# Cross attention and FFN on one core: reordered transfers, a last group in halves, and the division by the softmax sum moved behind the regrouping

## The chip, the cores and the metric

The kernel runs on one core of one Trainium2 chip. The metric is the device time of one execution in microseconds, lower is better. All times here are of this one core.

## The reference

There are 64 sequences of 64 tokens with 128 features, and as many context tokens. What is computed:

```
q  = layernorm(x) @ Wq.T + bq          16 heads of 8 features
k  = ctx @ Wk.T + bk ;  v = ctx @ Wv.T + bv
a  = softmax(where(mask, -inf, q k^T * 8**-0.5)), 0 where masked
x1 = x + a v
h  = relu(layernorm(x1) @ w1.T + b1)    512 features, rounded to a float with 4 exponent and 3 mantissa bits
y  = x1 + round(h @ round(w2).T + b2)   rounded to 5 exponent and 10 mantissa bits
```

Both masks come as inputs: one over query and key positions, one over the tokens of each sequence.

## The kernel before

**Tiling.** The 64 sequences are 8 groups (NG) of 8. A group is 512 tokens (GT), held as 4 pairs of sequences, so that a tile of 128 partitions is one pair. A group is handled in 8 steps (CH); the main loop runs over t, with group i = t // 8 and step n = t % 8. Each engine has its own copy of this loop, an order written by hand, and semaphores tie them together. Every engine works in the order of its list, and a wait holds all that is behind it.

**Stages of a group.** (1) VectorE: statistics (L454), variance (L461) and normalization (L468) of x; GpSimd makes the inverse deviation (L298, L300). TensorE transposes the result (L673) and projects queries (L678), keys (L661) and values (L690) in float32. ScalarE takes the high half precision part (L343, L354, L367), VectorE the rest (L474, L504), so that later products run in two or three half precision terms. (2) SP copies the parts into k_stack and q_stack (three buffers each), rows 64 and up, by DMA: one issue of the key mask (km), two of the high part and one of the low part. The other rows of these buffers are filled once with constants ("fills": L317 on GpSimd, L346 on ScalarE, L550 and L556 on VectorE; fill_values, L562). (3) scores_for_max (L704): the scores of a chunk, 10 chunks ahead of the loop (LEAD), whose row maxima VectorE takes (L482). After the 8th chunk of a group they are negated (L492 to L499), transposed (L717), copied by ScalarE (L375) and put in q_stack by DMA (load_max_rows). (4) scores (L731): scores less maximum. ScalarE takes two exponentials (L393 in float32, L396 in half precision), GpSimd the difference p_lo (low_probs, L325). (5) weighted_values (L750), two steps behind: three terms into ps_pv. Each head has 9 columns (VC), 8 of values and one that sums the probabilities. (6) VectorE, attention_out, once for each pair of sequences, at steps 4 and 6 of the group and 0 and 2 of the next: p_sum (L516), p_inv (L519), the product with p_inv out of PSUM into attn_q (L521). (7) regroup(g, two): four DMAs bring the rows of two pairs from head order to token order, attn_q to attn. VectorE adds them to x (add_attention, L530), and takes the statistics for the FFN. (8) transposes (n = 7 of the next group), FFN up in four parts (L760, ScalarE h_q L381), FFN down (L768, L772), ScalarE's copy (L387), VectorE's last add (add_ffn, L535) and SP's store_y.

**Order around the change.** SP is one queue. In pass i it runs load_keys(i+2), regroup(i-1, 1), load_queries(i+2), load_max_rows(i+1), regroup(i, 0), store_y(i-2), then the loads of x and ctx for group i+5. TensorE's last items of a group, at n = 7, are the transposes of the FFN of group i-1, weighted_values of chunk t-2, and keys(i+3), which waits until VectorE has read the bank of values(i+2) (L504). In TensorE's list `keep_busy(count)` issues matmuls without use (L651). GpSimd's list ahead of the loop ends with the fill of k_stack[2], L316 to L319; inverse_deviation(2, 0) is run at t = 0, behind low_probs(0). LAST is 80, so that 16 more steps without scores finish groups 6 and 7.

## Time and profile before

| what | value |
|---|---|
| three runs, us | 257.49, 261.24, 262.52 |
| median, us | 261.24 |
| profiled execution, its own time, us | 263.03 |
| its span (first to last instruction), us | 261.1 |
| mean granted TensorE clock, of full speed | 0.791 |
| instructions | 7898 |

The page and all rows are of the one profiled execution. PE is TensorE (PEld its weight loads), DVE VectorE, ACT ScalarE, POOL GpSimd, SP the queue that issues nearly all DMAs (SPq its issues). L and a number is a line of the kernel. In a row of a timeline, [2.46 <-DMA q_stack<-q_lo] says that the engine sat idle for 2.46 us until that transfer landed. An idle engine that nobody waits for costs nothing.

### The profile page before, as it was taken

What the parts mean: (1) busy time and instruction counts of PE and PEld (TensorE: products, weight loads), DVE (VectorE), ACT (ScalarE), POOL (GpSimd) and SP (SyncE); (2) the same over time, 40 slices, a digit from 0 to 9 for tenths busy, and PEclk for the clock granted to TensorE, in tenths of its full rate; (3) what the DMA queues carried; (4) which work ended last, traced back from release to release, by engine and by line L of the source; (5) the groups of instructions that cost most, each with busy time, mean ns of one, the idle gap of its engine ahead of it and who ended that gap; (6) DMA issues with size and microseconds to landing.
All of it is one profiled execution on the core that took longest, in us unless ns stands there. A gap on an engine that the chain in (4) does not pass through costs nothing.

```text
span 261.1 us, 7898 instructions
## 1 busy us (share of the span) xinstructions
PE 189.7 (73%) x3255; PEld 126.4 (48%) x3255; DVE 173.7 (67%) x447; ACT 141.3 (54%) x229; POOL 108.0 (41%) x108
## 2 busy tenths in 40 slices
PE   7732976369398489949957996699489759657392
PEld 2311552248367357735655675368366535532231
DVE  4879396597967967896758777795576773571401
ACT  4650172327468438745963786397458648803231
POOL 1796000516438514752545365254435535730100
PEclk9995577559869659977996899599759858958959
DMA  6440006302042131200430042113111011001011
GB/s 228 134 142 0 3 7 204 124 23 63 10 137 68 48 109 62 84 21 7 151 111 24 15 120 68 25 43 102 46 28 52 14 25 54 23 10 50 10 43 40
DMA packets 20683, 16.50 MB, mean 63 GB/s; under 512 B 10652, under 2 KB 17448, under 8 KB 20648
## 3 DMA queue, kind: packets, MB, share of 16 engines
q1 hardware_dynamic: 20264, 15.79, 19.9%
q8 instruction: 26, 0.43, 0.6%
q10 hardware_dynamic: 384, 0.21, 0.3%
q14 instruction: 9, 0.07, 0.1%
HBM read 5.11 MB, written 2.10 MB: 28 GB/s over the span
## 4 chain that ended last, share of the span: by engine, by line
DVE 29%; PE 22%; issue 18%; SPq 10%; POOL 9%; DMA 8%; ACT 2%; POOLq 1%; DVEq 0%
SPq L195 10%; DVE normed L468 7%; DVE row_max L482 6%; PE ps_c L760 5%; POOL p_lo L325 4%; PE ps_a L661 4%; DMA attn<-attn_q 4%; DMA q_stack<-q_lo 3%; PE ps_c L673 3%; DVE stats L454 3%; POOL k_stack L317 3%; DVE p_inv L519 2%; DVE x_all L530 2%; PE ps_s L704 2%; PE ps_s L731 2%
## 5 line engine op out<-in xcount | busy, mean ns | idle before, releaser
L325 POOL TENSOR_TENSOR p_lo<-probs,p_hi 128x512 f16<-128x512 f32 x64 | 74.4, 1165 | 104.4 <-ACT p_hi L396 104.4
L482 DVE TENSOR_REDUCE row_max<-ps_s 128x8 f32<-128x512 f32 x64 | 43.3, 683 | 15.1 <-PE ps_s L704 14.5
L393 ACT ACTIVATE probs<-ps_s 128x512 f32<-128x512 f32 x64 | 38.2, 596 | 10.5 <-PE ps_s L731 9.2
L704 PE MATMUL ps_s<-k_stack,q_stack 96*64 96x64 f16 x1024 | 30.6, 211 | 16.3 <-DMA q_stack<-q_lo 15.9
L468 DVE TENSOR_SCALAR normed<-x_all,mean_var,rstd 128x128 f32<-128x128 f32 x64 | 31.8, 558 | 12.5 <-POOL rstd L300 12.5
L760 PE MATMUL ps_c<-normed_t,weights_sb 128*128 128x512 f32 x58 | 37.6, 734 | 2.2 <-ACT h_q L381 1.7
L396 ACT ACTIVATE p_hi<-ps_s 128x512 f16<-128x512 f32 x64 | 37.9, 592 | 0.0
L704 PEld LDWEIGHTS ps_s<-k_stack,q_stack 96*64 96x64 f16 x1024 | 25.1, 126 | 20.7 <-DMA q_stack<-q_lo 17.2
L731 PE MATMUL ps_s<-q_stack,k_stack 98*64 98x64 f16 x1024 | 31.5, 210 | 2.1 <-DMA q_stack<-max_rows 2.1
L731 PEld LDWEIGHTS ps_s<-q_stack,k_stack 98*64 98x64 f16 x1024 | 24.0, 122 | 13.7 <-issue 8.6
L381 ACT ACTIVATE h_q<-ps_c,weights_sb 128x512 fp8e4<-128x512 f32 x29 | 19.9, 687 | 15.4 <-PE ps_c L760 15.0
L750 PE MATMUL ps_pv<-v_hi,p_hi 128*128 128x36 f16 x256 | 27.7, 186 | 0.0
L750 PEld LDWEIGHTS ps_pv<-v_hi,p_hi 128*128 128x128 f16 x256 | 23.1, 102 | 9.1 <-issue 7.4
L750 PEld LDWEIGHTS ps_pv<-v_lo,p_hi 128*128 128x128 f16 x256 | 22.3, 102 | 10.3 <-issue 9.7
L750 PE MATMUL ps_pv<-v_lo,p_hi 128*128 128x36 f16 x256 | 26.9, 182 | 0.0
L750 PE MATMUL ps_pv<-v_hi,p_lo 128*128 128x36 f16 x256 | 26.9, 182 | 0.0
L673 PE MATMUL ps_c<-first_sb,normed 128*128 128x128 f32 x32 | 8.5, 416 | 21.1 <-DVE normed L468 21.1
L750 PEld LDWEIGHTS ps_pv<-v_hi,p_lo 128*128 128x128 f16 x256 | 21.5, 99 | 0.0
L298 POOL TENSOR_SCALAR var_eps<-mean_var 128x4 f32<-128x4 f32 x16 | 5.1, 322 | 30.0 <-DVE mean_var L461 29.9
L530 DVE TENSOR_TENSOR x_all<-x_all,attn 128x256 f32<-128x256 f32 x16 | 8.2, 512 | 13.7 <-DMA attn<-attn_q 13.6
L300 POOL TENSOR_TENSOR rstd<-var_eps,minus_half 128x4 f32<-128x4 f32 x16 | 16.6, 1038 | 1.3
L454 DVE BATCH_NORM_STATS2 stats<-x_all 128x6 f32<-128x128 f32 x64 | 14.7, 282 | 3.5 <-DMA x_all<-in_x 2.9
(77 smaller groups left out, 287.0 us busy)
## 6 DMA issues: line engine op xcount, KB each, us to landing
x_all<-in_x SPq DMA_DIRECT2D x8, 256.0 KB, 3.7
ctx_all<-in_ctx_t SPq DMA_DIRECT2D x8, 256.0 KB, 3.9
k_stack<-k_hi SPq DMA_DIRECT2D x16, 128.0 KB
q_stack<-q_hi SPq DMA_DIRECT2D x16, 128.0 KB
attn<-attn_q SPq DMA_DIRECT2D x64, 32.0 KB, 1.9
out<-x_all SPq DMA_DIRECT2D x8, 256.0 KB, 2.1
k_stack<-k_lo SPq DMA_DIRECT2D x8, 128.0 KB
q_stack<-q_lo SPq DMA_DIRECT2D x8, 128.0 KB
```

The source lines that it names most:

```text
L195: sp.dma_start(dst, src).then_inc(signal, 16)
L325: nc.gpsimd.tensor_tensor(p_lo[:, c % 4], probs[:, c % 2], p_hi[:, c % 4], ALU.subtract).then_inc(p_lo_done, 1)
L381: nc.scalar.activation(h_q[:, c], ps, ACT.Relu, bias=b1_sb[:, c:c + 1], saturate=False).then_inc(h_done, 1)
L393: nc.scalar.activation(probs[:, c % 2], ps_s2[:, c % 2], ACT.Exp, scale=HD ** -0.5).then_inc(p_done, 1)
L396: nc.scalar.activation(p_hi[:, c % 4], ps_s2[:, c % 2], ACT.Exp, scale=HD ** -0.5).then_inc(p_hi_done, 1)
L454: nc.vector.bn_stats(stats[n][:, j], x_tile(g, j)).then_inc(bn_done[n], 1)
L468: last = nc.vector.tensor_scalar(normed[n][:, j], x_tile(g, j), mean_var[n][:, j, 0:1], rstd[n][:, j:j + 1], ALU.subtract, ALU.mult)
L482: nc.vector.tensor_reduce(row_max[:, n // 2, 8 * (n % 2):8 * (n % 2) + 8], ps_s1[:, n % 2].rearrange("p (h k) -> p h k", h=8), AX_X, ALU.m ...
L704: last = nc.tensor.matmul(part(ps_s1, half)[:, n % 2, h * S:(h + 1) * S], q_stack[g % STACKS][0:S1_ROWS, 8 * (n % 2) + h, tokens], k_stack ...
L731: last = nc.tensor.matmul(part(ps_s2, half)[:, n % 2, h * S:(h + 1) * S], k_stack[g % STACKS][0:S2_ROWS, head, tokens], q_stack[g % STACKS ...
L750: last = nc.tensor.matmul(out_cols, p[:, c % 4, u * 128:(u + 1) * 128], v[g % STACKS][:, j * HP + pair].rearrange("p b h c -> p (b h c)"), ...
L760: nc.tensor.matmul(ps, w1_sb[:, c * 128:(c + 1) * 128], normed_t[1][:], start=True, stop=True).then_inc(f1_ps, 1)
```

## The change

- **The division.** attention_out moves from VectorE to ScalarE and becomes one copy of 128x288 from ps_pv to attn_q, sums included. attn_q and attn grow by the 9th column (288 bytes per piece for 256). VectorE's add_attention now does p_sum, p_inv and the product (into attn_scaled), once for each two pairs, ahead of the add. attn_in becomes two semaphores.
- **SP's order.** In pass i: load_keys(i+2), store_y(i-3), regroup(i-1, 1), load_queries(i+2), loads of x and ctx, load_max_rows(i+1), regroup(i, 0). Ahead of the loop load_keys(1) moves behind load_max_rows(0).
- **Fills.** GpSimd no longer fills k_stack[2]: ScalarE fills 8 of its heads in two parts, VectorE 8 (fill_half_keys). ScalarE's fill of k_stack[1] is cut in parts. GpSimd runs inverse_deviation(2, 0) ahead of its loop.
- **TensorE.** keep_busy(8) twice becomes 18 and 12. weighted_values goes ahead of the FFN's transposes. For group 6 the FFN's up matmuls use two banks in turn.
- **End.** The loop stops at 64 steps. What follows is written out: group 6 finishes as a whole, group 7 (LG) in two halves of 256 tokens with banks of their own; two of the four DMAs of regroup(7, 1) are issued by ScalarE's queue.

The diff, cut to its core:

```diff
+HT = GT // 2
+LG = NG - 1
...
-            return (ps_a[:], ps_s1[:, 0], ps_s1[:, 1], ps_c[:])[c] if g == NG - 1 else ps_c[:]
-
-        LAST = NC + 2 * CH
+            return ps_a[:] if g == NG - 2 and c % 2 == 1 else ps_c[:]
+
+        def last_up_bank(half, c):
+
+            return ((ps_s1[:, 1], ps_a, ps_s2[:, 0], ps_s1[:, 0]),
+                    (ps_a, ps_s2[:, 0], ps_s1[:, 0], ps_c))[half][c][:, 0:HT]
+
+        def last_down_bank(half):
+
+            return (ps_s1[:, 1], ps_a)[half][:, 0:HT]
+
+        def last_transposed_bank(half):
+
+            return (ps_s1[:, 0], ps_c)[half][:, 0:HT]
...
-                    sp.wait_ge(k_set[g], 2)
+                    sp.wait_ge(k_set[g], (2, 3, 3)[g])
...
-            def regroup(g, two):
+            def regroup(g, two, both=range(2)):
                 sp.wait_ge(attn_q_done, PAIRS * g + 2 * two + 2)
                 if g > 0:
-                    sp.wait_ge(x1_done, 2 * (g - 1) + two + 1)
-                for heads in range(2):
+                    sp.wait_ge(scaled_done, 2 * (g - 1) + two + 1)
+                for heads in both:
                     for half in range(2):
-                        load(part(attn, half)[:, two, :, heads * S:(heads + 1) * S],
-                             part(attn_q, heads)[:, two, :, 2 * half + heads], attn_in)
+                        load(part(attn, half)[:, two, :, heads * HP * VC:(heads + 1) * HP * VC],
+                             part(attn_q, heads)[:, two, :, 2 * half + heads], attn_in[two])
...
+            def store_last(half):
+                sp.wait_ge(y_done, NG + half)
+                tiles = slice(LG * PAIRS + 2 * half, LG * PAIRS + 2 * half + 2)
+                load(out[:, tiles], x_all[:, tiles], y_out)
...
             load_ctx(2)
-            load_keys(1)
             load_x(3)
             load_ctx(3)
             load_max_rows(0)
+            load_keys(1)
             load_queries(1)
             load_x(4)
             load_ctx(4)
 
-            for i in range(NG + 2):
+            for i in range(NG):
                 if group(i + 2):
                     load_keys(i + 2)
+                if group(i - 3):
+                    store_y(i - 3)
                 if group(i - 1):
                     regroup(i - 1, 1)
                 if group(i + 2):
                     load_queries(i + 2)
-                if group(i + 1):
-                    load_max_rows(i + 1)
-                if group(i):
-                    regroup(i, 0)
-                if group(i - 2):
-                    store_y(i - 2)
                 if group(i + 5):
                     load_x(i + 5)
                     load_ctx(i + 5)
-            sp.wait_ge(y_out, 16 * NG)
+                if group(i + 1):
+                    load_max_rows(i + 1)
+                regroup(i, 0)
+            store_y(LG - 2)
+            regroup(LG, 1, range(1))
+            store_y(LG - 1)
+            store_last(0)
+            store_last(1)
+            sp.wait_ge(y_out, 16 * (NG + 1))
...
-            pool.wait_ge(halves_in, 16)
-            for half in range(2):
-                nc.gpsimd.tensor_copy(k_stack[2][:, half * HP:(half + 1) * HP].rearrange("p h (b s) -> p (h b) s", s=S),
-                                      halves_sb[:, 128 + S:128 + 2 * S].unsqueeze(1)
-                                      .broadcast_to([128, HP * 2 * PAIRS, S])).then_inc(k_set[2], 1)
+            inverse_deviation(2, 0)
...
+            for half in range(2):
+                pool.wait_ge(mv_done[1], PAIRS * LG + 2 * (half + 1))
+                if half == 0:
+                    pool.wait_ge(normed_done[1], LG)
+                nc.gpsimd.tensor_scalar(var_eps[1][:, 2 * half:2 * half + 2], mean_var[1][:, 2 * half:2 * half + 2, 1], EPS,
+                                        None, ALU.add).then_inc(var_done[1], 1)
+                pool.wait_ge(var_done[1], NG + half)
+                nc.gpsimd.tensor_tensor(rstd[1][:, 2 * half:2 * half + 2], var_eps[1][:, 2 * half:2 * half + 2],
+                                        minus_half[:, 0:2], ALU.pow).then_inc(rstd_done[1], 1)
...
+            def last_hidden(half, c):
+                act.wait_ge(f1_ps, 4 * (LG + half) + c + 1)
+                act.wait_ge(f2_ps, LG)
+                nc.scalar.activation(h_q[:, c, half * HT:half * HT + HT], last_up_bank(half, c), ACT.Relu,
+                                     bias=b1_sb[:, c:c + 1], saturate=False).then_inc(h_done, 1)
...
+            def attention_out(g, j):
+                act.wait_ge(pv_ps, 2 * (PAIRS * g + j + 1))
+                if g > 0 and j % 2 == 0:
+                    act.wait_ge(attn_in[j // 2], 64 * g)
+                nc.scalar.copy(attn_q[:, j // 2, j % 2].rearrange("p b (h c) -> p b h c", c=VC),
+                               ps_pv[:, j % 2, 0:HP * 4 * VC].rearrange("p (h b c) -> p b h c", b=4, c=VC)).then_inc(attn_q_done, 1)
...
+            fill_keys(1, HP, HP + 4)
             normed_out(1, 0, ps_a)
+            values_high(0)
             queries_high(1)
-            values_high(0)
-            fill_keys(1, HP, H)
+            fill_keys(1, HP + 4, H)
+            fill_keys(2, 0, 4)
             max_rows_out(0)
             values_high(1)
-            for t in range(LAST):
+            fill_keys(2, 4, HP)
+            for t in range(NC):
...
+                if group(i) and n == 4:
+                    attention_out(i, 0)
+                if group(i) and n == 6:
+                    attention_out(i, 1)
+                if group(i - 1) and n == 0:
+                    attention_out(i - 1, 2)
+                if group(i - 1) and n == 2:
+                    attention_out(i - 1, 3)
...
+            attention_out(LG, 2)
+            hidden(LG - 1, 0, up_bank(LG - 1, 0))
+            attention_out(LG, 3)
+            act.wait_ge(attn_q_done, PAIRS * NG)
+            act.wait_ge(scaled_done, 2 * LG)
+            for half in range(2):
+                act.dma_start(part(attn, half)[:, 1, :, HP * VC:2 * HP * VC],
+                              part(attn_q, 1)[:, 1, :, 2 * half + 1]).then_inc(attn_in[1], 16)
+            for c in range(1, 4):
+                hidden(LG - 1, c, up_bank(LG - 1, c))
+            ffn_out(LG - 1)
+            for half in range(2):
+                last_normed_out(half)
+                for c in range(4):
+                    last_hidden(half, c)
+                last_ffn_out(half)
...
-            def attention_out(g, j):
-                done = PAIRS * g + j + 1
-                dve.wait_ge(pv_ps, 2 * done)
-                if g > 0 and j % 2 == 0:
-                    dve.wait_ge(attn_in, 64 * (2 * (g - 1) + j // 2 + 1))
-                products = ps_pv[:, j % 2, 0:HP * 4 * VC].rearrange("p (h b c) -> p h b c", b=4, c=VC)
-                nc.vector.tensor_scalar(p_sum[:], products[:, :, :, HD].rearrange("p h b -> p (h b)"), 1e-30, None,
-                                        ALU.max).then_inc(sum_done, 1)
+            def add_attention(g, two):
+                done = 2 * g + two + 1
+                products = attn[:, two].rearrange("p j (h c) -> p (j h) c", c=VC)
+                dve.wait_ge(attn_in[two], 64 * (g + 1))
+                nc.vector.tensor_scalar(p_sum[:], products[:, :, HD], 1e-30, None, ALU.max).then_inc(sum_done, 1)
                 dve.wait_ge(sum_done, done)
                 nc.vector.reciprocal(p_inv[:], p_sum[:]).then_inc(inv_done, 1)
                 dve.wait_ge(inv_done, done)
-                nc.vector.tensor_tensor(
-                    attn_q[:, j // 2, j % 2].rearrange("p b (h d) -> p b h d", d=HD),
-                    products[:, :, :, 0:HD].rearrange("p h b d -> p b h d"),
-                    p_inv[:].rearrange("p (h b) -> p b h", b=4).unsqueeze(3).broadcast_to([128, 4, HP, HD]),
-                    ALU.mult).then_inc(attn_q_done, 1)
-
-            def add_attention(g, two):
-                dve.wait_ge(attn_in, 64 * (2 * g + two + 1))
+                nc.vector.tensor_tensor(attn_scaled[:], products[:, :, 0:HD],
+                                        p_inv[:].unsqueeze(2).broadcast_to([128, 2 * H, HD]),
+                                        ALU.mult).then_inc(scaled_done, 1)
+                dve.wait_ge(scaled_done, done)
                 xs = x_all[:, g * PAIRS + 2 * two:g * PAIRS + 2 * two + 2]
-                nc.vector.tensor_tensor(xs, xs, attn[:, two], ALU.add).then_inc(x1_done, 1)
+                nc.vector.tensor_tensor(xs, xs, attn_scaled[:].rearrange("p (j h) d -> p j (h d)", j=2),
+                                        ALU.add).then_inc(x1_done, 1)
...
-            fill_values(1)
             values_low(0)
             norm_stats(2, 0, range(PAIRS))
             norm_variance(2, 0)
+            fill_values(1)
+            norm_apply(2, 0)
             values_low(1)
-            norm_apply(2, 0)
-            for t in range(LAST):
+            fill_half_keys(2, HP)
+            for t in range(NC):
...
-                if group(i) and n == 4:
-                    attention_out(i, 0)
-                if group(i) and n == 6:
-                    attention_out(i, 1)
                 if group(i - 1) and n == 0:
-                    attention_out(i - 1, 2)
                     add_attention(i - 1, 0)
                     norm_stats(i - 1, 1, (0, 1))
-                if group(i - 1) and n == 2:
-                    attention_out(i - 1, 3)
...
+            add_attention(LG, 0)
+            last_stats(0)
+            last_variance(0)
+            add_ffn(LG - 2)
+            last_apply(0)
+            add_attention(LG, 1)
+            last_stats(1)
+            last_variance(1)
+            add_ffn(LG - 1)
+            last_apply(1)
+            add_last_ffn(0)
+            add_last_ffn(1)
...
+                elif c >= 2:
+                    pe.wait_ge(h_done, 4 * g + c - 1)
...
+            def last_transposes(half):
+                pe.wait_ge(normed_done[1], NG + half)
+                if half == 1:
+                    pe.wait_ge(ffn16_done, LG)
+                bank = last_transposed_bank(half)
...
+            def last_down(half):
+                pe.wait_ge(h_done, 4 * (NG + half))
...
-            keep_busy(8)
+            keep_busy(18)
...
-            keep_busy(8)
-            for t in range(LAST):
+            keep_busy(12)
+            for t in range(NC):
...
+                if t >= 2:
+                    weighted_values(t - 2)
                 if group(i - 1) and n == 7:
                     transpose_normed(i - 1, 1, ps_c)
-                if 0 <= t - 2 < NC:
-                    weighted_values(t - 2)
                 if group(i + 3) and n == 7:
                     keys(i + 3)
+
+            weighted_values(NC - 2)
+            ffn_up(LG - 1, 0, up_bank(LG - 1, 0))
+            weighted_values(NC - 1)
+            for c in range(1, 4):
+                ffn_up(LG - 1, c, up_bank(LG - 1, c))
+            ffn_down(LG - 1)
+            last_transposes(0)
+            for c in range(4):
+                last_up(0, c)
+            last_down(0)
+            keep_busy(6)
+            last_transposes(1)
+            for c in range(4):
+                last_up(1, c)
+            last_down(1)
...
```

## Rows read from the trace of the kernel before

**Rows 1.** The page, part 1: busy us (share of span), instructions.

```profile
PE 189.7 (73%) x3255; PEld 126.4 (48%) x3255; DVE 173.7 (67%) x447; ACT 141.3 (54%) x229; POOL 108.0 (41%) x108
```

**Rows 2.** Windows by stage: length, busy of five engines, granted clock, DMA share, GB/s.

```profile
0.00:44.65 44.65, 28.88 (x206) 14.18 (x206) 32.03 (x62) 19.02 (x16) 16.50 (x16) 0.77 0.31 100
44.65:73.12 28.47, 17.32 (x383) 12.19 (x384) 20.88 (x43) 12.32 (x22) 11.61 (x12) 0.71 0.21 61
73.12:169.18 96.06, 77.69 (x1584) 56.48 (x1584) 73.67 (x214) 61.05 (x107) 46.75 (x48) 0.82 0.24 71
169.18:191.85 22.67, 18.24 (x401) 13.94 (x400) 15.23 (x42) 15.78 (x28) 10.61 (x10) 0.88 0.19 58
191.85:213.32 21.47, 16.51 (x356) 12.27 (x353) 14.59 (x37) 13.06 (x24) 10.89 (x10) 0.74 0.12 33
213.32:225.80 12.48, 12.13 (x224) 8.12 (x222) 7.24 (x23) 10.18 (x19) 5.78 (x5) 0.86 0.12 35
225.80:261.10 35.30, 18.93 (x110) 9.25 (x110) 10.06 (x28) 9.85 (x16) 5.89 (x7) 0.76 0.09 30
```

**Rows 3.** Timelines by engine, 0 to 55 us: start, length, instruction, [idle before <-releaser].

```profile
16.56 7.13 POOL L317 COPY k_stack<-halves_sb 128x4096 f16<-128x4096 f16 x2
...
16.71 7.58 DVE L468 TENSOR_SCALAR normed<-x_all,mean_var,rstd 128x128 f32<-128x128 f32 x4 [1.27 <-POOL rstd L300]
...
33.32 3.60 ACT L346 COPY k_stack<-halves_sb 128x4096 f16<-128x4096 f16 x1
...
35.55 0.22 DVE L499 TENSOR_TENSOR neg_max<-shifted,neg_max 128x64 f16<-128x64 f32 x1
...
36.35 2.28 DVE L550 COPY q_stack<-halves_sb 128x8192 f16<-128x8192 f16 x1
...
48.88 1.87 DVE L468 TENSOR_SCALAR normed<-x_all,mean_var,rstd 128x128 f32<-128x128 f32 x4 [5.45 <-POOL rstd L300]
...
53.71 0.75 DVE L474 SCALAR_TENSOR_TENSOR k_lo<-ps_a,first_sb,k_hi 128x512 f16<-128x512 f32 x1
```

**Rows 4.** Groups by line and shape: busy us, mean ns, idle before.

```profile
L521 DVE TENSOR_TENSOR attn_q<-ps_pv,p_inv 128x256 f32<-128x256 f32 x32 | 13.6, 424 | 1.1
...
L519 DVE RECIPROCAL p_inv<-p_sum 128x32 f32<-128x32 f32 x32 | 11.3, 353 | 1.1
...
L516 DVE TENSOR_SCALAR p_sum<-ps_pv 128x32 f32<-128x32 f32 x32 | 5.8, 181 | 10.7 <-PE ps_pv L750 10.7
...
L387 ACT CAST ffn<-ps_c 128x512 f16<-128x512 f32 x8 | 4.7, 585 | 5.8 <-PE ps_c L772 5.8
```

**Rows 5.** The tile attn: instructions that read or write it, ns min/median/max.

```profile
L530 DVE TENSOR_TENSOR x_all<-x_all,attn x16: 414/424/1262, 76.2 to 243.0; 128x256 f32<-128x256 f32 x16
```

**Rows 6.** Timelines of SP, DVE and PE in group 4.

```profile
150.31 0.35 SPq L195 DMA_DIRECT2D out<-x_all  x1
...
153.46 3.41 SPq L195 DMA_DIRECT2D attn<-attn_q  x4
...
158.31 0.61 SPq L195 DMA_DIRECT2D q_stack<-q_lo  x1
...
158.21 1.00 DVE L530 TENSOR_TENSOR x_all<-x_all,attn 128x256 f32<-128x256 f32 x1 [1.95 <-DMA attn<-attn_q]
...
161.28 1.08 DVE L468 TENSOR_SCALAR normed<-x_all,mean_var,rstd 128x128 f32<-128x128 f32 x4
...
163.82 1.99 DVE L468 TENSOR_SCALAR normed<-x_all,mean_var,rstd 128x128 f32<-128x128 f32 x4
165.73 1.39 DVE L504 TENSOR_TENSOR v_lo<-ps_a,v_hi 64x512 f16<-64x512 f32 x2
...
161.35 0.44 PE L704 MATMUL ps_s<-k_stack,q_stack 96*64 96x64 f16 x16 [2.46 <-DMA q_stack<-q_lo]
```

**Rows 7.** Timelines of SP and DVE behind the last scores.

```profile
239.11 2.55 SPq L195 DMA_DIRECT2D attn<-attn_q  x4
...
242.98 0.42 DVE L530 TENSOR_TENSOR x_all<-x_all,attn 128x256 f32<-128x256 f32 x1 [3.89 <-DMA attn<-attn_q]
```

85 lines of the change are left out of this document (63 added, 22 removed).

## Prediction

> **What bounds the kernel now.** I read the page's busy shares first [rows 1]: no engine is above 73%, so no engine's total work is the bound; the order in which they wait for each other is. I then cut the span by windows whose edges are the first matmul of L731 of a group [rows 2]: 44.65 us before the first one (head), 28.47 for group 0, 96.06 for groups 1 to 4 (24.0 each), 22.67, 21.47 and 12.48 for groups 5 to 7, and 35.30 behind that (tail). In the window of groups 1 to 4 TensorE is busy 77.7 of 96.1 us, VectorE 73.7, ScalarE 61.1, GpSimd 46.8. A fifth to a third is idle on each. Three places hold most of the idle time.
>
> The head [rows 3]: GpSimd fills k_stack[2] from 16.56 for 7.13 us. VectorE's four L468 instructions start at 16.71 and take 7.58 us, although four of them take 1.08 us elsewhere [rows 6]. They end when the fill ends. Later the same L468 of group 2 sits idle 5.45 us for GpSimd's rstd, which GpSimd runs only behind its first low_probs, and that waits for the first exponential. The long stretch ends with L474 at 53.71 + 0.75 = 54.46, which lets TensorE transpose group 2.
>
> The end of each group [rows 6], in group 4, which runs from 144.35 to 169.18: SP's store of y is issued at 150.31, behind add_ffn, and only behind it the km, k_hi and k_lo issues of the next loop pass, then four regroup issues at 153.46 (3.41 us), then q_hi, and q_lo at 158.31. TensorE waits 2.46 us for q_lo, until 161.35, and VectorE waits 1.95 us for the regrouped rows, until 158.21. Behind that, L468 for the FFN runs from 163.82 to 165.81, L504 follows, and keys(i+3) waits for L504, ahead of the next group's scores.
>
> The tail [rows 7]: one chain of full-width steps, regroup (issued at 239.11), add at 242.98, then statistics, transposes, FFN up and down, and the last add, to the end at 261.1.
>
> **Head, edit by edit.** The fill leaves GpSimd: k_stack[2] is filled by two ScalarE copies of 4 heads each and one VectorE copy of 8 heads. L468 of group 1 then ends at 16.71 + 1.08 = 17.8 instead of 24.29: 6.5 us. The maxima of group 0 follow. Before they need 24.29 to 35.77 (35.55 + 0.22, the end of L499). The 10 added heat matmuls fit the wait for q_stack ahead of the first scores; without that cover they would cost some 2 us. With less idling TensorE's clock, 0.77 of full on average in the head [rows 2], should be nearer its upper level, so I take 9 us of shift at L499, bounded by 6.5 (stage unchanged) and 10. So L499 ends at 26.8. VectorE's list behind it is q_lo 0.75, queries fill 2.28, v_lo 1.4, statistics and variance 1.3, values fill 0.9: to 33.4. Now rstd follows at once (1.3, since no low_probs stands ahead), L468 1.1, v_lo 1.4, the half fill of k_stack[2] some 1.2, queries fill 2.28, values fill 0.9, k_lo 0.75: 42.3 instead of 54.46. The sum is -12; the two DMA moves (max_rows ahead of load_keys(1)) let the first exponential start before this and cost nothing. ScalarE's filling is as long as before plus 1.8 + 1.8 (half of 3.60 each [rows 3]), and ends near 36, still ahead of VectorE. I take **-12.5**, between -10 and -14.5. Group 0 after that loses two attention_out on VectorE (below) ahead of v_lo, which gates keys(3): **-2** (-1 to -2.5).
>
> **The product on ScalarE.** VectorE loses 32 times p_sum, p_inv and the product, 181 + 353 + 424 ns [rows 4], and gets 16 times the same three over the regrouped rows: p_sum and p_inv have 32 columns as before, the new product 256 as before. That is 16 x 0.96 = 15.3 us less busy time, about 1 us per group on the path (the one at n = 6 goes; the one at n = 4 is replaced by the divide). ScalarE gets 32 copies of 128x288 out of PSUM. The trace has none. The nearest row is L387, 585 ns for 128x512 from PSUM; in proportion to the columns it is 0.33, whole it is 0.59. I take 0.42, four per group, 1.7 us. The far upper bound is the strided fill at 3.60 us [rows 3]. Busy ScalarE goes from 61.05/4 = 15.3 to 17.0 per group of 24. In steps 0 and 2 it idles before h_q, in step 4 before ffn16, in step 6 before max_rows, so at 0.42 the queue behind (h_q, exponentials) hardly moves. Group 7 has no such gaps: 10.2 busy in 12.48, plus 1.7; there I charge **+0.5** (0 to +1.5).
>
> The Trainium skill (ScalarE's row in the table of "VectorE: DVE Perf Modes", section on the TRN2 errata) prices a PSUM read at 172 cycles plus one per column at 1.2 GHz: by it the copy would be an estimated 0.38 us, and the sum would stay.
>
> **SP's order.** load_keys(i+2) no longer stands behind the store; the store of group i-3 stands behind it, and VectorE has made that y at about 5.9 us of the group. Then regroup(i-1, 1), whose copy ScalarE has done at about 6.8; four issues take 2.6 and the last lands 1.9 behind its issue (as from 239.11 + 3 x 0.65 to 242.98 [rows 7]), so 10.7 us into the group, where VectorE's step 4 arrives at 10.9. Before it was 158.21 - 144.35 = 13.9. q_lo is issued at 10.8 and lands 3.0 later (158.31 to 161.35), at 13.8, and TensorE's step 6 asks at 14.5: **the 2.46 us wait goes**. Moved behind regroup are x and ctx (2 issues, 0.9 us) ahead of max_rows; these are not asked for until the next group, and cost nothing. If they did, max_rows would be late by 0.9.
>
> What is late next is VectorE. From 10.9: p_sum, p_inv, divide, add 1.6; statistics 0.5; a maximum 0.7; negate 0.8; variance 0.3; L468 for group i+3 1.1; a maximum 0.7; L468 for the FFN 1.1 to 2.0; L504 1.4. That ends at 19.1 to 20.0, and keys at 1.1 to 2.1 gives 20.2 to 22.1. I take 21.5 against 24.0: four groups **-10** (-6 to -15.5). TensorE's transposes now stand behind weighted values, so these 0.4 us are under the wait. Group 5 has no keys and no L468 for i+3 behind: **-3.5** (-2 to -5), since its own wait for q_lo, of the same kind, goes. Group 6 has no scores ahead; only the cold start of its first steps goes: **-2** (0 to -4).
>
> **Tail.** Two halves replace the full-width last group, and regroup(7, 1) is issued by two engines: 4 issues become 2 and 2, 1.3 us earlier. FFN of group 6 uses two banks, so its up matmuls no longer wait for each h_q. I walk it: transposes(6) done at the same time or 0.4 later; FFN of 6 done 10 us behind it; half 0 passes 5 us (copy, four ups of 256 columns, four h_q, down), half 1 another 5.5 with 6 heat matmuls ahead of it (1.3 at full clock, nothing else to do at that time), then add and store, 2.5. That ends at 255.5 where now 261.1: **-5.5** (-3 to -7). Without the halves the chain from 242.98 would start 1.3 earlier only.
>
> Sum: -12.5 - 2 - 10 - 3.5 - 2 + 0.5 - 5.5 = -35. The profiled execution took 263.03 us (span 261.1 and 1.9 around it), so **228 us**. The median of three runs is 261.24, 0.7% below that execution; I don't subtract this, since terms so large are more often too large than too small. Bounds summed: -23 to -48, 240 to 215.
>
> **Rivals.**
> 1. *The divide collides with GpSimd.* L530, with both inputs in SBUF, takes 414 to 1262 ns [rows 5], while the old product, with one input in PSUM, has a mean of 424. L468 too takes 1.99 instead of 1.08 when p_lo runs [rows 6]. The new product reads attn and p_inv, both in SBUF. If it is always caught: 0.84 more at step 4 on the path of groups 1 to 6, 5 us: **233**. Against it: L530's median is 424, so most are not caught.
> The Trainium skill says the same ("SBUF — State Buffer", section Who interferes with whom): a VectorE instruction with two SBUF inputs contends with a GpSimd instruction that reads SBUF, and one waits for the other's whole length. By that rule the product moves from the free kind to the contended kind; the spread of L530 agrees.
> 2. *The head's wait stays.* If L468's 7.58 us were not GpSimd's fill but something else, or the first exponentials now wait for the ScalarE fills, 6.5 us come back: **234.5**. For it: only the coincidence of ends speaks for the fill. Against it: L468 had started at 16.71, so nothing it waits for was missing.
> 3. *The clock stays high.* With stalls of 2 to 4 us gone, keys and transposes run short, and each group needs 20.2: 5 less in groups 1 to 4, 3 in groups 5 and 6, 2 in the tail: **218**. For it: clocks of 0.82 and 0.88 in the middle [rows 2] have headroom. Against it: VectorE's chain is not TensorE's.
> 4. *ScalarE becomes the bound: slower.* Place: the copy at the head of ScalarE's in-order queue, with h_q, q_hi and the next exponentials behind it. With c per copy a group needs 15.3 + 4c. Head and tail give 18 us, 2.2 per group, so it decides from 15.3 + 4c = 26.2, c = 2.7. At 3.0 a group takes 27.3, 8 x 3.3 - 18 = +8: **271**. For it: the strided fill at 3.60 [rows 3]. Against it: that has 4096 columns.
>
> **Chances.** Forecast 0.55, rival 1 0.15, rival 2 0.12, rival 3 0.13, rival 4 and anything near its threshold 0.05. Range 216 to 242: rival 3 at its middle and the unfavourable bounds are inside. A measurement of this kernel tells about 2% from no change; within 2% is 256 to 268, and only rival 4 reaches it: 0.02, and 0.03 for slower.
>
> **What would show it.** Right: L468 of group 1 at 1.1 us; k_lo of group 2 ready near 42; no wait of L704 for q_lo above 1 us in groups 1 to 5; group period near 21.5; the largest idle before TensorE at the group's end put down to L468 or L504; the copy near 0.42; the tail behind the last scores near 30. Wrong: ScalarE over 85% busy with h_q or exponentials late, waits for attn growing at step 4, the first scores later than 36, or a period above 23.

## The result and the profile after

| | before | after |
|---|---|---|
| median, us | 261.88 | 243.00 (241.59 to 246.45) |
| profiled execution, us | 263.03 | 242.33 |
| its span, us | 261.1 | 240.3 |
| mean granted TensorE clock | 0.791 | 0.836 |

The ratio is 0.9351, with a 95% interval from 0.9164 to 0.9537; it leaves out executions that fell in a slower state of the chip (246.45 is one), and so isn't the quotient of the two medians. The change takes 19 us off; forecast were 33 to 35, and 243.0 lies just above the range of 216 to 242.

The page's first part answers to [rows 1]: ScalarE is busy 12 us longer, VectorE only 3 us less, though 32 sums, reciprocals and products have become 16 (15 us, [rows 4]): other instructions have grown, p_sum from a mean of 181 ns out of PSUM to 583 ns out of SBUF.

```profile
PE 189.0 (79%) x3284; PEld 125.3 (52%) x3284; DVE 170.6 (71%) x401; ACT 153.7 (64%) x270; POOL 105.3 (44%) x108
```

The windows by stage, cut as in [rows 2] at the first matmul of the scores (L835): head, group 0, groups 1 to 4, then group 4 alone, groups 5, 6, 7, tail.

```profile
0.00:32.74 32.74, 26.66 (x219) 12.88 (x219) 24.11 (x60) 19.67 (x17) 10.15 (x16) 0.95 0.38 124
32.74:60.71 27.97, 18.13 (x385) 12.71 (x384) 23.46 (x40) 16.05 (x27) 13.08 (x11) 0.72 0.32 95
...
60.71:155.65 94.94, 80.54 (x1585) 56.20 (x1584) 76.70 (x190) 64.65 (x123) 47.42 (x48) 0.81 0.24 68
131.13:155.65 24.52, 20.64 (x404) 14.05 (x403) 19.02 (x48) 16.98 (x32) 11.72 (x12) 0.85 0.21 59
155.65:177.44 21.79, 18.33 (x401) 13.61 (x400) 16.69 (x35) 16.39 (x31) 10.56 (x10) 0.89 0.21 62
177.44:198.75 21.31, 15.96 (x354) 11.58 (x353) 13.59 (x32) 14.14 (x27) 11.00 (x10) 0.82 0.12 32
198.75:211.34 12.59, 12.10 (x222) 8.03 (x221) 4.65 (x11) 11.11 (x22) 6.03 (x5) 0.86 0.14 38
211.34:240.30 28.96, 17.32 (x125) 10.26 (x125) 11.35 (x35) 11.64 (x25) 7.09 (x9) 0.87 0.13 38
```

| stage | forecast | measured |
|---|---|---|
| head | -12.5 | 44.65 to 32.74: -11.9 |
| group 0 | -2 | -0.5 |
| groups 1 to 4 | -10 | 96.06 to 94.94: -1.1 |
| group 5, group 6 | -3.5, -2 | -0.9, -0.2 |
| group 7 | +0.5 | +0.1 |
| tail | -5.5 | 35.30 to 28.96: -6.3 |

Head and tail came as forecast. The loop hardly moved: 2.2 us in groups 1 to 6 for 15.5. That is nearly the whole miss (1.5 us more are group 0's). Group 4 shows it. VectorE's timeline, from the arrival of the regrouped rows:

```profile
143.69 0.19 DVE L593 TENSOR_SCALAR p_sum<-attn 128x32 f32<-128x32 f32 x1 [0.68 <-DMA attn<-attn_q]
143.91 0.35 DVE L595 RECIPROCAL p_inv<-p_sum 128x32 f32<-128x32 f32 x1
144.30 0.88 DVE L597 TENSOR_TENSOR attn_scaled<-attn,p_inv 128x256 f32<-128x256 f32 x1
145.21 0.42 DVE L602 TENSOR_TENSOR x_all<-x_all,attn_scaled 128x256 f32<-128x256 f32 x1
...
147.93 1.09 DVE L547 TENSOR_SCALAR normed<-x_all,mean_var,rstd 128x128 f32<-128x128 f32 x4
148.93 0.69 DVE L561 TENSOR_REDUCE row_max<-ps_s 128x8 f32<-128x512 f32 x1
149.56 2.72 DVE L547 TENSOR_SCALAR normed<-x_all,mean_var,rstd 128x128 f32<-128x128 f32 x4
152.20 1.39 DVE L583 TENSOR_TENSOR v_lo<-ps_a,v_hi 64x512 f16<-64x512 f32 x2
```

GpSimd's timeline at the same time:

```profile
148.41 1.04 POOL L326 TENSOR_TENSOR rstd<-var_eps,minus_half 128x4 f32<-128x4 f32 x1
149.42 2.26 POOL L347 TENSOR_TENSOR p_lo<-probs,p_hi 128x512 f16<-128x512 f32 x2
```

SP's and TensorE's timelines:

```profile
137.99 0.35 SPq L212 DMA_DIRECT2D out<-x_all  x1
138.66 2.62 SPq L212 DMA_DIRECT2D attn<-attn_q  x4
```

```profile
152.34 1.12 PE L777 MATMUL ps_c<-first_sb,normed 128*128 128x128 f32 x4 [2.97 <-DVE normed L547]
153.64 2.08 PE L765 MATMUL ps_a<-ctx_all,first_sb 128*128 128x512 f32 x2 [0.19 <-DVE v_lo L583]
```

Read against [rows 6]: SP issues the regroup 7.5 us into the group (before 9.1), and TensorE's 2.46 us for q_lo are gone. But the FFN's normalization took 1.99 us and now takes 2.72: it begins 0.14 us behind the moment at which GpSimd starts two p_lo without a gap, and ends 0.6 us behind them (152.28 against 151.68). TensorE stands 2.97 us for it, and its clock in the stretch behind that wait is half of full speed, 1.2 GHz (the columns are those of the stages; the clock is the third number from the end):

```profile
152.30:155.70 3.40, 3.17 (x8) 1.27 (x10) 1.97 (x3) 0.58 (x1) 0.00 (x0) 0.50 0.20 37
```

Over the whole span, TensorE's waits (us in total, times, longest):

```profile
PE ps_c L777 <- DVE normed L547: 20.0, 7, 3.6
...
PE ps_s L808 <- DMA q_stack<-q_lo: 2.9, 4, 1.6
```

In the kernel before these two were 21.1 us in 8 times and 15.9 in 6. The wait for q_lo is taken away as forecast; the one for the normalization has grown from 2.6 to 2.9 us a time. And in groups 1 to 4 TensorE is busy 80.5 us for 77.7 with the same matmuls: part of what it no longer waits, it now needs to run them.

### The profile page after: what moved, and what is told of

Same layout as the page of the kernel before. It is cut to its first block, busy times and chain, and to the rows that moved or that the text cites. A ratio compares the mean times of both kernels' runs of the same rounds, so it can differ in the third digit from the quotient of the medians.

```text
span 240.3 us, 7958 instructions
## 1 busy us (share of the span) xinstructions
PE 189.0 (79%) x3284; PEld 125.3 (52%) x3284; DVE 170.6 (71%) x401; ACT 153.7 (64%) x270; POOL 105.3 (44%) x108
## 3 DMA queue, kind: packets, MB, share of 16 engines
q1 hardware_dynamic: 20120, 15.98, 22.5%
## 4 chain that ended last, share of the span: by engine, by line
DVE 38%; PE 28%; issue 10%; POOL 7%; DMA 5%; ACT 5%; SPq 3%; ACTq 1%; POOLq 0%; DVEq 0%
DVE normed L547 11%; PE ps_c L866 8%; DVE row_max L561 6%; PE ps_a L765 4%; DMA attn<-attn_q 4%; POOL p_lo L347 4%; DVE v_lo L583 4%; PE ps_s L835 3%; SPq L212 3%; PE ps_s L808 3%; DVE stats L533 2%; DVE q_stack L649 2%; POOL rstd L326 2%; DVE x_all L602 2%; DVE attn_scaled L597 2%
## 5 line engine op out<-in xcount | busy, mean ns | idle before, releaser
L347 POOL TENSOR_TENSOR p_lo<-probs,p_hi 128x512 f16<-128x512 f32 x64 | 77.3, 1211 | 80.7 <-ACT p_hi L448 80.3
L866 PE MATMUL ps_c<-normed_t,weights_sb 128*128 128x512 f32 x52 | 35.4, 768 | 0.7 <-ACT normed_t L388 0.3
L547 DVE TENSOR_SCALAR normed<-x_all,mean_var,rstd 128x128 f32<-128x128 f32 x60 | 29.0, 544 | 7.8 <-POOL rstd L326 7.8
L808 PE MATMUL ps_s<-k_stack,q_stack 96*64 96x64 f16 x1024 | 29.6, 207 | 4.4 <-DMA q_stack<-q_lo 2.9
L835 PE MATMUL ps_s<-q_stack,k_stack 98*64 98x64 f16 x1024 | 31.1, 209 | 0.0
L835 PEld LDWEIGHTS ps_s<-q_stack,k_stack 98*64 98x64 f16 x1024 | 23.7, 121 | 11.7 <-issue 8.2
L854 PEld LDWEIGHTS ps_pv<-v_hi,p_hi 128*128 128x128 f16 x256 | 22.5, 100 | 10.5 <-issue 8.1
L808 PEld LDWEIGHTS ps_s<-k_stack,q_stack 96*64 96x64 f16 x1024 | 24.0, 122 | 7.5 <-DMA q_stack<-q_lo 3.7
L854 PEld LDWEIGHTS ps_pv<-v_lo,p_hi 128*128 128x128 f16 x256 | 21.8, 100 | 10.5 <-issue 10.2
L854 PE MATMUL ps_pv<-v_lo,p_hi 128*128 128x36 f16 x256 | 26.6, 181 | 0.0
L411 ACT ACTIVATE h_q<-ps_c,weights_sb 128x512 fp8e4<-128x512 f32 x26 | 17.9, 688 | 10.0 <-PE ps_c L866 10.0
L777 PE MATMUL ps_c<-first_sb,normed 128*128 128x128 f32 x28 | 7.8, 434 | 20.0 <-DVE normed L547 20.0
L593 DVE TENSOR_SCALAR p_sum<-attn 128x32 f32<-128x32 f32 x16 | 9.3, 583 | 14.0 <-DMA attn<-attn_q 13.9
L388 ACT COPY normed_t<-ps_c 128x512 f32<-128x512 f32 x7 | 4.1, 585 | 23.1 <-PE ps_c L777 23.1
L755 PE MATMUL ps_s<-heat 128*128 128x512 f16 x59 | 17.2, 437 | 1.4 <-DVE heat L675 1.4
```

The source lines that it names most:

```text
L347: nc.gpsimd.tensor_tensor(p_lo[:, c % 4], probs[:, c % 2], p_hi[:, c % 4], ALU.subtract).then_inc(p_lo_done, 1)
L411: nc.scalar.activation(h_q[:, c], ps, ACT.Relu, bias=b1_sb[:, c:c + 1], saturate=False).then_inc(h_done, 1)
L547: last = nc.vector.tensor_scalar(normed[n][:, j], x_tile(g, j), mean_var[n][:, j, 0:1], rstd[n][:, j:j + 1], ALU.subtract, ALU.mult)
L755: nc.tensor.matmul(ps_s2[:, 1], heat[:, 0:128], heat[:], start=True, stop=True)
L808: last = nc.tensor.matmul(part(ps_s1, half)[:, n % 2, h * S:(h + 1) * S], q_stack[g % STACKS][0:S1_ROWS, 8 * (n % 2) + h, tokens], k_stack ...
L835: last = nc.tensor.matmul(part(ps_s2, half)[:, n % 2, h * S:(h + 1) * S], k_stack[g % STACKS][0:S2_ROWS, head, tokens], q_stack[g % STACKS ...
```

## Experiments

"Period" is the distance between the first exponentials of two groups; in the changed kernel groups 1 to 6 have 22.1, 24.3, 24.0, 24.5, 21.8 and 21.3, in the kernel before 22.4, 23.8, 25.0, 24.8, 22.7 and 21.5. Theory A: VectorE is held by GpSimd's p_lo while it normalizes. Theory B: TensorE's low clock sets the period. Theory C: it is SP's order, with which the rows land late. "Heat" are matmuls without use. The ratios are against the kernel before, which ran beside each (its median there was 260.37 to 262.64). The differences below are between medians; the changed kernel's own executions spread from 241.59 to 246.45, so one of under 3 us against it is not clear. The periods of a profile vary too: e8 and e12 have the changed kernel's code up to group 7, and 23.4 and 22.9 in group 2 for its 24.3.

| kernel | median, us | ratio, 95% interval |
|---|---|---|
| e1 p_lo held | 235.11 | 0.8967, 0.8914 to 0.9020 |
| e17 before, p_lo held | 256.65 | 0.9776, 0.9722 to 0.9829 |
| e3 division on VectorE | 245.38 | 0.9360, 0.9307 to 0.9412 |
| e9 e3, p_lo held | 237.91 | 0.9118, 0.9077 to 0.9159 |
| e4 SP's order back | 249.93 | 0.9542, 0.9478 to 0.9606 |
| e5 fill on GpSimd | 249.77 | 0.9558, 0.9493 to 0.9624 |
| e2 VectorE's order moved | 241.22 | 0.9225, 0.9145 to 0.9306 |
| e7 e1 and e2 | 233.49 | 0.8942, 0.8888 to 0.8996 |
| e11 e1, v_lo early | 237.56 | 0.9062, 0.8975 to 0.9149 |
| e6 10 heat | 238.43 | 0.9079, 0.9023 to 0.9135 |
| e10 e7, 4 heat | 232.86 | 0.8909, 0.8835 to 0.8983 |
| e13 e11, 10 heat | 234.08 | 0.8955, 0.8886 to 0.9025 |
| e14 e1, 4 heat | 232.37 | 0.8860, 0.8803 to 0.8917 |
| e19 e14, store behind regroup | 221.84 | 0.8472, 0.8369 to 0.8574 |
| e15 e19, copy early | 220.86 | 0.8418, 0.8364 to 0.8472 |
| e18 store behind, copy early | 240.54 | 0.9189, 0.9090 to 0.9288 |
| e12 tail not staggered | 246.87 | 0.9428, 0.9342 to 0.9514 |
| e8 no heat in the tail | 242.64 | 0.9107, 0.9018 to 0.9196 |

### e1: p_lo waits for the normalization

```diff
 for t in range(NC):          # GpSimd
     i, n = t // CH, t % CH
+    if group(i - 1) and n == 6:
+        pool.wait_ge(normed_done[1], i)
     low_probs(t)
```

> The changed kernel, but GpSimd waits ahead of low_probs of step 6 until VectorE has normalized for the FFN (L547), so that no p_lo runs beside it. Theory A (each group's end waits for VectorE, which is held by p_lo during L547: 2.7 us for four instructions that take 1.1 alone): L547 of the FFN falls to 1.1 us, TensorE's wait ahead of its transposes from 2.8 to about 1.2, groups 1 to 7 get 1.6 us shorter each, the kernel comes to about 231 us against 242. Theory B (the low clock of TensorE behind the stall sets the length): 0 to 3 us faster, since a stall of over 1 us remains. Theory C (transfers in SP's queue come too late): no change. If p_lo of steps 6 and 7 then comes too late for the exponentials, it is slower than the changed kernel.

Measured 235.11, 7.9 us less than the changed kernel. In group 4 (VectorE, then GpSimd, then TensorE):

```profile
145.53 1.11 DVE L549 TENSOR_SCALAR normed<-x_all,mean_var,rstd 128x128 f32<-128x128 f32 x4
```

```profile
146.72 2.27 POOL L347 TENSOR_TENSOR p_lo<-probs,p_hi 128x512 f16<-128x512 f32 x2 [1.30 <-DVE normed L549]
```

```profile
146.69 1.11 PE L779 MATMUL ps_c<-first_sb,normed 128*128 128x128 f32 x4 [1.36 <-DVE normed L549]
```

The normalization falls from 2.72 to 1.11, TensorE's wait from 2.97 to 1.36, each by 1.6. The period of groups 2 to 4 is 22.1 to 22.5. The collision is a cause, with its price shown, but neither theory A's 231 nor the forecast period of 21.5 is reached.

### e17: the same wait in the kernel before

> The kernel before with the one wait of e1: GpSimd's p_lo of step 6 stands behind the FFN's normalization. This asks how much of e1's 8 us is the collision's own price, which the kernel before paid too (its normalization took 1.99 us in group 4 rather than 1.1), and how much the change gains once it is gone. If the collision was new with the change (theory A as first stated), the kernel before gains 0 to 2 us: 259 to 261, and the change is then worth 24 to 26 us without it. If the kernel before paid it as well, it gains 4 to 8 us: 253 to 257, and the loop of the change is worth little in either arrangement.

Measured 256.65, 5.3 less than the kernel before beside it (261.98). So the kernel before paid most of the price too, and "new with the change" falls. Of its first seven normalizations for the FFN two take 1.11 us, three 1.94 to 2.06 and the last two 2.82 and 2.72; the changed kernel's take 2.70 to 2.85 in all seven. Without the collision the change takes 256.65 to 235.11, 21.5 us; with it, 19. That the change made it dearer, by 2.6 us, is not clear of the spread.

### e3 and e9: the division back on VectorE

```diff
-                if group(i) and n == 4:         # ScalarE: the copies
-                    attention_out(i, 0)
...
+                if group(i) and n == 4:         # VectorE: p_sum, p_inv, product, as before
+                    attention_out(i, 0)
...
-            nc.vector.tensor_tensor(attn_scaled[:], products[:, :, 0:HD], ...)
```

All four copies go back and the pieces have 256 columns again; e9 adds e1's wait.

> The changed kernel with the division back on VectorE out of PSUM and the old widths, all else as changed. My prediction's step (1 us per group off VectorE's path by the move to ScalarE): 8 us slower than the changed kernel, about 250. Theory A (what the move saved is given back by the collision of the new p_sum and product, which read SBUF, with p_lo, and by L547 meeting p_lo): within 2 us of the changed kernel, 240 to 244.

> e3 (maximum of the sum, reciprocal and product on VectorE straight out of PSUM as in the kernel before, 245.4 us) and e1's wait of GpSimd together. If the product on ScalarE and the division after the regroup were worth nothing in the loop only because the collision with GpSimd's p_lo took their gain back (theory A), then with the collision away the difference between this kernel and e1 (235.1 us) is larger than that of e3 and the changed kernel (2.4 us): 5 to 8 us, so 240 to 243. If VectorE's work for the division is hidden in either arrangement, the difference is 1 to 3 us: 236 to 238.

Measured 245.38 and 237.91: 2.4 and 2.8 us more than the changed kernel and e1; only the second is clear of the spread, and 245.38 lies between e3's two expectations. e3's periods in groups 2 to 4 are those of the changed kernel (24.2, 24.2, 24.0); it is longer in group 0 (26.7 for 25.5) and behind the first exponential of group 7 (42.4 for 40.9). In group 4 the add behind the landing and the FFN's normalization of e3:

```profile
145.38 0.81 DVE L591 TENSOR_TENSOR x_all<-x_all,attn 128x256 f32<-128x256 f32 x1 [0.36 <-DMA attn<-attn_q]
...
151.00 2.03 DVE L529 TENSOR_SCALAR normed<-x_all,mean_var,rstd 128x128 f32<-128x128 f32 x4
```

The normalization takes 2.03, not 2.72: the product of step 6 stands ahead of it, and the first of the two p_lo (149.95 to 151.11) has passed meanwhile. So the move costs 0.7 us in the normalization. But with p_lo held (e9) it is worth about as little, so that is not what hides its gain. From the landing of the rows to the start of this normalization VectorE takes 5.87 us in the changed kernel (143.69 to 149.56), 5.62 in e3 (145.38 to 151.00) and 5.61 in the kernel before (158.21 to 163.82, [rows 6]): the sum, reciprocal and product that the change adds behind the landing (1.5 us) outweigh the ones that it takes from step 6 (0.95). With the division ahead of the regroup, those of step 4 ran before the rows were there.

### e4: SP's order back

```diff
-                if group(i - 3):
-                    store_y(i - 3)
                 if group(i - 1):
                     regroup(i - 1, 1)
...
                 regroup(i, 0)
+                if group(i - 2):
+                    store_y(i - 2)
+                loads of x and ctx of group i + 5
```

> The changed kernel with SP's order in the loop as before (store of group i-2 and loads last, ahead of the next group's keys). Theory C (SP's order carries the loop): the waits for q_lo of 2.5 to 3.5 us come back in groups 1 to 5 and the kernel is 8 us or more slower than the changed one, 250. Theory A (the wait for q_lo only stood in front of the wait for VectorE): the waits come back, but the groups get at most 1 us longer, 242 to 247.

Measured 249.93, 6.9 more. Groups 3 and 4 have 27.4 and 26.6, and TensorE waits for q_lo as in the kernel before:

```profile
PE ps_s L807 <- DMA q_stack<-q_lo: 15.3, 7, 4.8
```

The measured time is where theory C puts it. So SP's order does what the prediction said: it takes the wait for q_lo off, and is worth about 7 us.

### e5: the fill back on GpSimd

```diff
+            for half in range(2):               # GpSimd, ahead of inverse_deviation(2, 0)
+                nc.gpsimd.tensor_copy(k_stack[2][...], ...).then_inc(k_set[2], 1)
...
-            fill_keys(2, 0, 4)                  # ScalarE, and fill_keys(2, 4, HP)
-            fill_half_keys(2, HP)               # VectorE
```

> The changed kernel with the third key stack filled by GpSimd ahead of the groups, as in the kernel before, rather than in three pieces by VectorE and ScalarE. If the head's gain of 12 us is this one edit (the normalization of group 1 runs beside the fill and takes 7.6 us, and k_lo of group 1 follows it), the first scores come at 39 to 42 us rather than 32.7 and the time is 249 to 252. If the head's gain comes mostly from the order of the head's loads on SP, the first scores come at 33 to 35 and the time is 243 to 245.

Measured 249.77, 6.8 more; the first exponential comes at 44.0 instead of 35.9. VectorE's timeline of e5, then of the changed kernel:

```profile
16.77 7.58 DVE L550 TENSOR_SCALAR normed<-x_all,mean_var,rstd 128x128 f32<-128x128 f32 x4 [1.27 <-POOL rstd L326]
```

```profile
16.71 1.12 DVE L547 TENSOR_SCALAR normed<-x_all,mean_var,rstd 128x128 f32<-128x128 f32 x4 [1.27 <-POOL rstd L326]
```

The reader sees the same instruction, released at the same time, with and without GpSimd's fill beside it. The head's gain is mostly this edit: 8.1 us of the 9.2 by which the change makes the first exponential earlier (45.1 before).

### e2, e7, e11: VectorE's order

```diff
-                if group(i + 2) and n == 7:     # v_lo: e2, e7, e11
+                if group(i + 2) and n == 6:
                     values_low(i + 2)
-                if group(i + 3) and n == 5:     # e2, e7
+                if group(i + 3) and n == 7:
                     norm_apply(i + 3, 0)
```

Neither place is part of the change: the kernel before has both where the changed kernel has them (step 7 and step 5), other than e7's expectation says.

> The changed kernel with only the two VectorE moves of e7 (v_lo of group i+2 back to step 6, the normalization of group i+3 back to step 7), GpSimd not held. If VectorE's list between landing and FFN normalization is what bounds (theory A), the FFN's normalization comes 1 to 2 us earlier, but it may then still lie beside p_lo: 236 to 242. If the moves of the change on VectorE's list were neutral, 243 within 1 us.

> The changed kernel with three edits: GpSimd's pair of p_lo of step 6 waits for the FFN's normalization (as in e1, which measured 235.1 us), and VectorE's list is changed back at two places to the order of the kernel before: v_lo of group i+2 at step 6 ahead of the maxima rather than at step 7, and the normalization of group i+3 (4 instructions) at step 7 rather than 5. If what bounds the loop of e1 is VectorE's list from the regrouped piece's landing to the FFN's normalization (theory A), taking the 1.1 us of group i+3's normalization from between them and putting v_lo's 1.4 us into the wait for rstd helps by 1 to 1.5 us in each of groups 1 to 5: period near 21, time 228 to 231 us. If the loop of e1 is bounded by TensorE's own work at its clock (theory B: 22.1 to 22.5 us of period in e1 with 20 us of TensorE busy), the period stays at 22 and the time is 234 to 236. If keys of group i+3 are late because v_lo now stands ahead of them elsewhere, the time is above 236.

> e1 (GpSimd's p_lo pair waits for the FFN's normalization, 235.1 us) with v_lo of group i+2 moved from step 7 to step 6, as in e7, but the normalization of group i+3 left at step 5. In e7 that normalization stood behind the FFN's, beside the p_lo that had been pushed there, and took 2.42 us in group 3 rather than 1.1. If that collision is what kept e7 (233.5) from the 228 to 231 forecast for it, this kernel has both normalizations at 1.1 us and v_lo in the wait for rstd: 229 to 232. If v_lo's place is worth nothing because keys wait for something else, 234 to 236.

e2: 241.22 with executions from 239.34 to 248.45, inconclusive. e7: 233.49, 1.6 less than e1 instead of 4 to 7, and outside both expectations. In e7 the other normalization meets the pushed-back p_lo:

```profile
121.63 1.11 DVE L549 TENSOR_SCALAR normed<-x_all,mean_var,rstd 128x128 f32<-128x128 f32 x4
122.66 0.68 DVE L563 TENSOR_REDUCE row_max<-ps_s 128x8 f32<-128x512 f32 x1
123.27 2.42 DVE L549 TENSOR_SCALAR normed<-x_all,mean_var,rstd 128x128 f32<-128x128 f32 x4
```

e11 takes this collision away and is still slower than e1: 237.56, outside both expectations. There v_lo (1.39) stands ahead of the FFN's normalization, which ends 21.9 us behind the group's first exponential rather than 18.4; in e1 it runs beside TensorE's transposes. The idea that v_lo fits into the wait for rstd was wrong, and theory A doesn't account for what the period still lacks.

### e6, e10, e13, e14: heat ahead of the FFN's transposes

```diff
 def transpose_normed(g, n, ps):
+    if n == 1:
+        pe.wait_ge(max_rows_ready, min(g + 3, NG))
+        pe.wait_ge(ffn16_done, g)
+        keep_busy(10, ps[:])      # 4 in e10 and e14
     pe.wait_ge(normed_done[n], g + 1)
```

> The changed kernel with 10 matmuls without use into the free bank ahead of the transposes of the FFN at the end of each group, in the wait for VectorE. Theory B (the low clock behind this stall costs the rest): keys fall from 2.08 to about 1.06 us, the first step of a group from 3.2 to about 2.2, groups 2 to 7 get 2 us shorter, the kernel comes to 230 to 233. Theory A: keys falls too (1 us on the path), but the following steps are then waited for by VectorE, and it comes to 236 to 240. If the heat outlasts the wait: no gain or slower.

> e7 (233.5 us) with 4 heat matmuls ahead of the FFN's transposes (0.9 us at full clock, which fits its wait of up to 2.0 us). If the low clock behind that wait costs, 2 to 4 us less than e7: 229.5 to 231.5; if only VectorE's list bounds, 233 to 235.

> e11 and, as in e6, 10 heat matmuls of 128x512 ahead of the FFN's transposes, into the bank that these fill anyway. They only keep TensorE busy while it waits for VectorE. e6 gave 4.6 us beside the changed kernel (238.4 against 243.0). If the clock and VectorE's list are two separate parts of what the period lacks, the gain adds: 4 to 5 us below e11. If with the wait shortened the heat no longer fits into it (10 matmuls are 2.2 us at full clock and the wait in e1 is at most 2.0), they stand on the path: the same as e11, or up to 3 us more.

> e1 (235.1 us) with 4 heat matmuls of 128x512 ahead of the FFN's transposes, both lists of VectorE as in the changed kernel. e13 against e11 gave 3.5 us with ten of them, e10 against e7 0.6 us with four. If the wait behind which TensorE runs its transposes and keys at the low clock costs, 231 to 233; if four are too few to change the clock there, 234 to 235.

Against the same kernel without them: 4.6 (e6), 0.6 (e10), 3.5 (e13) and 2.7 us (e14) less. e6 lies in theory A's range, e10 in neither of its two, e13 just short of its 4 to 5 us, e14 in the first of its two. The granted clock rises from 0.836 to 0.891 (e6) and from 0.829 to 0.881 (e14). From the first exponential of group 0 to that of group 7 the profiles have 160.6 us for 163.5 (e6), 155.3 for 158.9 (e13), but 156.5 for 155.1 (e14 and e1): e14's gain lies ahead of and behind its loop. Theory B holds for a part, not in e14's loop. The periods of e14 gave the lead to the rest: 20.7 and 20.3 in groups 1 and 2, then 24.1 and 23.6 in groups 3 and 4. Two windows of e14, groups 2 and 3:

```profile
81.50:101.80 20.30, 19.25 (x407) 13.30 (x407) 17.81 (x47) 16.77 (x34) 11.99 (x12) 1.00 0.29 82
101.80:125.90 24.10, 21.22 (x407) 14.88 (x407) 18.49 (x48) 17.05 (x34) 11.73 (x12) 0.86 0.24 63
```

The clock is 1.00 of full speed in the one and 0.86 in the other. What pass 3 has and pass 2 has not is add_ffn(i-3) and SP's store_y(i-3) (the loads of x and ctx end with pass 2). SP's timeline in group 4 of e14:

```profile
133.04 0.34 SPq L212 DMA_DIRECT2D out<-x_all  x1
133.49 2.88 SPq L212 DMA_DIRECT2D attn<-attn_q  x4
136.41 1.36 SPq L212 DMA_DIRECT2D q_stack<-q_hi  x2
137.81 0.61 SPq L212 DMA_DIRECT2D q_stack<-q_lo  x1
```

ScalarE's copy had ended at 131.52. SP stood at the store until VectorE's add_ffn ended at 133.01, and the regroup behind it was issued 1.97 us after the copy's end. In the changed kernel the copy ended at 138.63 in this group, 0.64 us behind the store's issue, and the regroup followed at once (138.66).

### e19, e15, e18: the store behind the regroup

```diff
-                if group(i - 3):
-                    store_y(i - 3)
                 if group(i - 1):
                     regroup(i - 1, 1)
+                if group(i - 3):
+                    store_y(i - 3)
```

e15 and e18 have this too:

```diff
+                if group(i - 1) and n == 2:     # ScalarE, moved from behind the exponentials
+                    attention_out(i - 1, 3)
                 exponentials(t)
```

> e14 with the regroup of step 2 made earlier from both sides: ScalarE copies the last pair's product ahead of the exponentials of step 2 instead of behind them, and SP stores y of group i-3 behind the regroup issues instead of ahead of them. If the landing of the regrouped rows bounds VectorE's step 4 (0.7 us of idle there in the changed kernel), the rows land about 1 us earlier and the period is 0.3 to 0.7 us shorter: 2 to 4 us less than e14. If VectorE's own list arrives at the same time as the rows, no difference beyond 1 us.

> e14 (232.4 us) with one of e15's two edits: SP's store of y of group i-3 behind the regroup, ScalarE's copy where the change puts it. In e14 the copy ends at 131.52, but the store is issued at 133.04, when VectorE has added the FFN's result (133.01), and the regroup only at 133.49. If the store ahead of the regroup is what makes the rows late, most of e15's gain comes with this edit alone: 221 to 225. If ScalarE's place of the copy does, 229 to 232.

> The changed kernel with only the two edits that e15 has over e14: the last pair's copy ahead of the exponentials of step 2, and SP's store of y behind the regroup. No wait of GpSimd, no heat. In e15 they took 11.5 us off e14. If the late landing is the main reason for the missing period and acts whether or not the FFN's normalization meets p_lo (theory C), 243 falls by 8 to 12: 231 to 235. If the rows' landing only becomes the bound once the collision is gone (theory A first), it falls by 0 to 4: 239 to 243.

e15: 220.86, 11.5 us less than e14 where at most 4 were expected. e19: 221.84, so the store's place is nearly all of it. Groups 1 to 6 of e19 have 19.5, 20.3, 20.3, 20.8, 19.5 and 18.7; all of the gain lies in the loop (143.9 us from the first exponential of group 0 to that of group 7, for 156.5). Its SP, VectorE and TensorE in group 4:

```profile
128.10 2.62 SPq L212 DMA_DIRECT2D attn<-attn_q  x4
130.76 1.15 SPq L212 DMA_DIRECT2D out<-x_all  x1
```

```profile
132.75 0.19 DVE L595 TENSOR_SCALAR p_sum<-attn 128x32 f32<-128x32 f32 x1 [0.30 <-DMA attn<-attn_q]
```

```profile
140.12 0.66 PE L783 MATMUL ps_c<-first_sb,normed 128*128 128x128 f32 x4 [0.46 <-DVE normed L549]
141.43 1.13 PE L767 MATMUL ps_a<-ctx_all,first_sb 128*128 128x512 f32 x2 [0.65 <-DVE v_lo L585]
```

Its windows of groups 3 and 4 have a clock of 1.00:

```profile
102.20:122.40 20.20, 19.02 (x407) 13.22 (x407) 18.56 (x48) 16.72 (x33) 11.85 (x12) 1.00 0.26 71
122.40:143.20 20.80, 19.17 (x409) 13.34 (x407) 18.63 (x48) 16.83 (x34) 11.74 (x12) 1.00 0.26 71
```

Against the changed kernel transposes fall from 1.12 to 0.66 us and keys from 2.08 to 1.13. e18, which is e15 without held p_lo and heat, gives only 2.5 us (240.54): rows land in time there (no idle ahead of p_sum at 141.47), but in group 3 the FFN's normalization still takes 2.70, and in group 4 the add behind the product is caught:

```profile
142.52 1.26 DVE L602 TENSOR_TENSOR x_all<-x_all,attn_scaled 128x256 f32<-128x256 f32 x1
```

So collision and late landing hold the same wait: the earlier landing alone gives 2.5 us (not clear of the spread), held p_lo alone 7.9; held p_lo and 4 heat give 10.6, and the store behind the regroup then 10.5 more. Theory C alone falls, and A alone falls. What no run separates is the heat's share: none has the store behind the regroup with p_lo held and no heat. Groups 3 and 4 have 22.5 and 22.4 in e1 and 24.1 and 23.6 in e14, so that without heat the store's price may be smaller than 10.5 us.

### e12 and e8: the tail

```diff
             add_attention(LG, 0)                # e12
+            add_attention(LG, 1)
             last_stats(0)
...
-            keep_busy(6)                        # e8
```

> The changed kernel with the last group's two halves no longer staggered on VectorE: the second half's product and addition come ahead of the first half's statistics, variance and normalization (the wait for the regroup stands ahead of both). If the halves gain because the first one's normalization and transposes are done while the second's rows are on their way, its normalization comes at 229.5 rather than 221.6 and the end is 1.5 to 3 us later: 244.5 to 246. If the first half waits for ScalarE's FFN of group 6 in any case (its copy starts at 228.04, 6.4 us behind its normalization), 243 to 244.

> The changed kernel without the 6 heat matmuls between the two halves of the last group. If they only fill TensorE's wait for the second half's normalization and keep its clock up, leaving them out makes the second half slower: 243.5 to 245. If they stand ahead of the second half's transposes on the path (1.46 us from 231.70 in the profile of the changed kernel), 241.5 to 242.5.

e12: 246.87, 3.9 more, above its expectation: both halves end late, since the second one's statistics then stand behind the first one's normalization. e8: 242.64, no difference in the median (executions from 237.99 to 249.46). Its profile shows the place: ScalarE's copy of the second half's transposes, in the changed kernel and then in e8:

```profile
233.41 0.37 ACT L421 COPY normed_t<-ps_c 128x256 f32<-128x256 f32 x1 [1.14 <-PE ps_c L888]
```

```profile
231.34 0.38 ACT L421 COPY normed_t<-ps_c 128x256 f32<-128x256 f32 x1
```

It follows the first half's last copy (231.90 and 231.07) by 1.51 and 0.27 us, so the 6 matmuls stand on the path with 1.2 us. That gain is too small for the time of the whole to show it.

## Why the prediction was right and wrong

**Right: head.** L547 of group 1 takes 1.12 us, k_lo of group 2 ends at 43.25 (forecast 42.3), the stage gives 11.9 of 12.5. e5 returns 6.8 us for the fill. Rival 2 (the wait stays) is refuted.

**Right: copy on ScalarE, and rival 4.** 32 copies have a median of 0.407 us, forecast 0.42:

```profile
L438 ACT COPY attn_q<-ps_pv x32: 391/407/433, 50.8 to 221.5; 128x288 f32<-128x288 f32 x32
```

ScalarE has 17.0 us busy in group 4, as worked out. Group 7 got 0.1 us longer for 0.5.

**Right: tail.** 28.96 for near 30. e12 puts the stagger of the halves at 3 to 4 us of it (3.9 between the medians, 3.4 between the profiled executions).

**Wrong: "I take 21.5 against 24.0", the group period.** The prediction's own sign of being wrong, a period above 23, came in groups 2 to 4. Its walk failed at three places, in us of group 4 from 131.13:

| | forecast | measured |
|---|---|---|
| VectorE reaches step 4 | 10.9 | 143.69 - 0.68: 11.9 |
| rows landed | 10.7 | 12.6 |
| landing to end of v_lo | 8.2 to 9.1 | 153.59 - 143.69: 9.9 |
| end of v_lo | 19.1 to 20.0 | 22.5 |
| next group's scores | 20.2 to 22.1, taken 21.5 | 24.5 |

(a) *"10.7 us into the group", the landing.* Rows landed at 12.6. The copy ended at 7.5 for 6.8, and the four pieces took 5.0 us from the first issue to the landing, for 3.9. The store ahead of them, priced at nothing with y at 5.9, was issued at 6.9, still 0.6 ahead of the copy's end: in this kernel it held nothing up in group 4, as forecast, but only by a near tie. It is paid once the copy comes earlier than y (e14), and there it is the largest price, up to 10.5 us (e19).

(b) *The normalization at 1.1 to 2.0.* It measured 2.70 to 2.85 in groups 1 to 6. The range came from [rows 6], where the first of the two p_lo (162.77 to 163.92 in the kernel before) was over as the normalization began. Two later ones in the same trace already took 2.82 and 2.72, where they began 0.13 us behind the start of two. Removing the product ahead of it moved it onto the start of two in groups 1 to 5 (e3 has 1.11 to 2.06 there). The term "about 1 us per group on the path" for the product failed with it: from the landing to this normalization the changed kernel takes 5.87 us for 5.62 (e3). So rival 1 (collision, 233) was right in kind and named the wrong instruction: L597 took 0.88 in group 4, but the median of the 16 is 0.43:

```profile
L597 DVE TENSOR_TENSOR attn_scaled<-attn,p_inv x16: 424/426/1099, 64.2 to 225.4; 128x256 f32<-128x256 f32 x16
```

The Trainium skill ("SBUF — State Buffer", section Who interferes with whom) says that tensor_scalar too can enter a mode that needs the pair of ports shared with GpSimd, and that whichever issues first has it for the whole instruction. The trace agrees: 2.72 us beside the two p_lo, 1.11 with them held, 7.58 beside the fill. By that rule the place of each SBUF instruction against GpSimd's list has to be walked too, not only its length.

(c) *TensorE behind the wait.* Keys took 2.08, the upper bound, behind a wait of 2.97 us; they still took 2.07 behind 1.36 (e1), and 1.13 in e19, behind 0.46 and 0.65. Rival 3 (the clock stays high, 20.2 a group) didn't happen in the changed kernel (clock 0.81 in groups 1 to 4) but is what e19 and e15 show: 20.2 to 20.8 us at a clock of 1.00. Its argument against itself, that VectorE's chain isn't TensorE's, leaves out that VectorE also waits for TensorE's scores (9.2 us in 13 times in the changed kernel).

Groups 5 and 6 (-3.5, -2) missed too, with the same normalization of 2.72; in e19 they have 19.5 and 18.7. Group 0's -2 was -0.5: e3's group 0 is 1.2 us longer than the changed kernel's, so the move gives something there, and what takes it back is open.

The bounds were also added up wrongly: their lesser ends (10, 1, 6, 2, 0 and 3, less 1.5 for group 7) make 20.5, not 23. The range would have ended at 242.5, still below 243.0.

**Where the forecast gain went.** The wait for q_lo went, and the wait for the FFN's normalization behind it, which the kernel before had as well, took its place (2.9 us a time): the normalization stood beside p_lo, and the rows landed 1.9 us later than forecast. Holding p_lo gave 7.9 us; the landing counts once p_lo is held. Open: how much of e19's 10.5 us is the wait itself and how much TensorE's clock behind it, since the two went together (in group 4 the rows landed 1.5 us earlier against the first exponential, and the period fell by 2.8); how much of it needs the heat; and what the head's other edits (loads, 10 more heat) gave beside the fill.

## What to carry to other kernels

When a step goes from an engine's list, look at what then starts earlier and which instruction of another engine it meets: here the normalization grew from 2.03 to 2.72 us. When a step moves behind a transfer, ask whether it ran in the wait for that transfer before: here 1.5 us that were hidden came behind the landing, and outweighed the 0.95 that went. Of an issue that is moved in a queue, compare its own release with that of the next item in every pass; a near tie costs nothing only until the other side gets faster. And where two causes hold one wait, undoing either alone can look small: the store's price showed only in a kernel with p_lo held (and heat), by periods that changed at the pass in which the store first runs.

## What was not expected of the hardware

- Small SBUF instructions of VectorE are hit as hard as large ones beside GpSimd's p_lo: p_sum with 32 columns takes from 176 ns to 1161. The longest starts at 167.46, 0.03 us behind a p_lo of 1.16 us, and ends 0.03 us behind it.

```profile
L593 DVE TENSOR_SCALAR p_sum<-attn x16: 176/610/1161, 62.8 to 224.7; 128x32 f32<-128x32 f32 x16
```

- Four heat matmuls took 1.87 us in group 4 of e14, behind waits of 1.38 us for q_lo and 0.87 for the maxima, and 1.04 in e19, where the wait for q_lo was 0.45. The stretch of the heat in e14, then in e19, has the lower and the upper of the two levels (1.2 and 2.4 GHz); in group 4 of e19 TensorE keeps the upper one throughout:

```profile
144.50:146.40 1.90, 1.90 (x12) 0.88 (x9) 1.89 (x6) 0.43 (x1) 1.04 (x1) 0.50 0.15 37
```

```profile
138.60:139.70 1.10, 1.07 (x11) 0.34 (x7) 1.10 (x4) 0.95 (x2) 0.25 (x1) 1.00 0.00 0
```
